# Three graph layers as one block: gathers written out, end rows gathered group by group behind the edges, the next layer's projection made while leaving

## The chip, the cores and the metric

The program runs on one core of one Trainium2 chip. The metric is device time in microseconds (us), the median of several runs; lower is better. A profiled execution of the same program gives the trace that is read below.

## The reference

A node table x of 3125 nodes by 128 features goes through four graph networks one after the other, over the same 100,000 edges (src, dst), sorted by dst. After each, x = layernorm(x + network(x)). The change touches the fourth, three layers of principal neighbourhood aggregation, with a self loop added to each node:

```
msg  = concat(h[src], h[dst]) @ Mw.T + Mb          # one message per edge
s1, s2 = segment_sum(msg, dst), segment_sum(msg * msg, dst)
mx, mn = segment_max(msg, dst), segment_min(msg, dst)
var  = relu(s2 / deg - (s1 / deg) ** 2);  std = sqrt(var + 1e-30)
agg  = concat(mx, mn, std, var)
u    = concat(h, agg, agg * logd / 4, agg * 4 / logd) @ Uw.T + Ub
u    = batchnorm(u * sqrt(1 / N))
h    = elu(layernorm(leaky_relu(u @ mix_w.T + mix_b) + h))
```

Since a message is a sum of a part of the source and a part of the target, the kernel projects every node once, P = h @ Mw_src.T, and takes maxima and minima over rows of P; the target's part is added afterwards. The third network and the second (attention over all nodes) come before and are nearly untouched.

## The kernel before

Engines: PE multiplies matrices, DVE and ACT work on vectors, POOL issues gathers (indirect DMAs), SP issues the other DMAs. Everything is float32. Nodes lie in 25 tiles of 128 (NT), in 7 groups of four tiles (NG, the last of one tile). Edges lie in 196 steps of 512 (GSTEPS, EI), four gathers of 128 rows each. For each layer, `principal_layer` (line 1884) opens three blocks one after the other; a block ends when every engine has reached its end, and the next starts together on all of them.

`enter_layer` (line 1237): PE makes three projections of h_t, group by group: P node by node (line 1262), then the target's part and the messages of the self loops (line 1264). ACT and DVE copy them out of PSUM in turn, and SP stores P to device memory (line 1297). The block ends when the stores have landed.

`extremes_and_sums` (line 1315): a loop over 7 spans of 7 turns of 4 steps (`steps`, line 1367). In each step POOL waits for an index tile that DVE copied (line 1477), adds two one-column tiles into a third (line 1404, an addition whose result nobody reads) and issues four gathers of P's rows into one of four buffers (line 1406). PE turns the rows (line 1455), DVE scans running maxima and minima with penalties that restart them at each target (line 1531), PE turns the results back (line 1418), ACT copies them out of PSUM (line 1578), and SP stores them to `extremes` in device memory (line 1588). Beside this PE sums the messages and their squares by target through the edge count matrix C (line 1448); at the end of a span DVE makes mean and variance, ACT the root, and PE the products with the weights (line 1424), which DVE adds into `update` (line 1515). The last span's products come after the loop. The block ends when all stores have landed.

`leave_layer` (line 1620): POOL gathers, for each node, the row of its last edge out of `extremes` (line 1661, 25 gathers). PE turns them group by group (line 1673), DVE takes maxima and minima with the target's part, PE multiplies (line 1683), DVE adds into `update` and takes the batch statistics. Then batch norm, the mixing product, the residual, the layer norm and the ELU, pipelined by groups, ending with DVE writing h_t (line 1805).

Semaphores order the work between engines. `s.at(n)` is a count from the start of the stage; `s.passed(n)` moves the start. In `attention` (line 975 on) SP loads 25 tiles of C into a ring of three (line 990), and in `prepare_layers` (line 1120) weights and per-node tables are made ready.

## Time and profile before

| | |
|---|---|
| median of 3 runs | 6308.8 us (6307.63 to 6309.9) |
| the profiled execution | 6311.06 us |
| its span | 6309.3 us |
| PE busy | 4358.8 us (69%) |
| DVE busy | 3813.8 us (60%) |
| ACT busy | 1978.5 us (31%) |
| POOL busy | 3122.9 us (49%) |
| moved by DMA | 1148.19 MB, mean 182 GB/s |

The span runs from the first to the last instruction; the time of the execution holds a little more. Busy time is that of instructions that compute or generate descriptors; waiting and branching don't count. The idle time that the profile gives for a group of instructions is that just ahead of them on their engine, with what ended it; "issue" means that it saw nothing that the engine waited for. PE means matrix multiplies and turnings, PEld the loads of weights for them.

### The profile page before, as it was taken

To read this page: it belongs to the slowest core of one execution; us is meant where nothing else is said; L and a number is where in the kernel's file an instruction comes from. 1 tells how busy PE (TensorE), PEld (TensorE's weight loads), DVE (VectorE), ACT (ScalarE), POOL (GpSimd) and SP (SyncE) were. 2 spreads that over 40 slices of the span, in tenths; PEclk is the share of its full clock that TensorE was granted. 3 is DMA by queue.
4 is the path that set the end of the run, shared out by engine and by line. 5 is a ranking of instruction groups with operands and counts; after the bars stand their busy time and mean duration, and the time that the engine had idled before them with its cause. 6 is when DMAs were issued, how large, how long until landed. Compare 5 with 4: busy or idle time off the path is not lost. (4 is left out here: it accounts for less than half of the span.)

```text
span 6309.3 us, 71860 instructions
## 1 busy us (share of the span) xinstructions
PE 4358.8 (69%) x18076; PEld 2507.0 (40%) x18077; DVE 3813.8 (60%) x4637; ACT 1978.5 (31%) x3489; POOL 3122.9 (49%) x3576
## 2 busy tenths in 40 slices
PE   5888768984007777766677776677777766776775
PEld 3444435552002222334444444444444434444443
DVE  7988752014999999423555554555555555555556
ACT  0122220002228888322333332333323223332332
POOL 5777751000000000005777776377777637777772
PEclk9999999995559999887889888888888888888887
DMA  2446568762321111346877776478787727787772
GB/s 57 130 147 183 179 195 268 276 233 83 116 91 61 51 61 51 137 155 201 249 240 245 245 247 185 123 244 250 244 248 241 221 86 244 246 249 245 243 249 60
DMA packets 716217, 1148.19 MB, mean 182 GB/s; under 512 B 74881, under 2 KB 570730, under 8 KB 696544
## 3 DMA queue, kind: packets, MB, share of 16 engines
q1 hardware_dynamic: 611536, 927.02, 43.8%
q0 software_dynamic: 104592, 220.10, 13.7%
q8 instruction: 41, 0.67, 0.0%
q14 instruction: 48, 0.39, 0.0%
HBM read 749.33 MB, written 397.49 MB: 182 GB/s over the span
## 5 line engine op out<-in xcount | busy, mean ns | idle before, releaser
L1406 POOL DMA_INDIRECT gathered<-P,gather_idx x2352 | 2237.3, 951 | 627.6 <-issue 575.7
L1531 DVE TENSOR_TENSOR_SCAN running<-pen_rows,running,ps 128x512 f32<-128x512 bf16 x1170 | 1434.0, 1267 | 3.1 <-issue 0.3
L1578 ACT COPY run_rows<-ps 128x512 f32<-128x512 f32 x1176 | 631.1, 588 | 2125.8 <-PE ps L1418 2122.5
L1448 PE MATMUL ps<-span_counts,powers 128*128 128x448 f32 x2100 | 1047.3, 628 | 39.1 <-DMA span_counts<-C 14.8
L1455 PE MATMUL ps<-ident,gathered 128*128 128x128 f32 x2352 | 424.6, 309 | 837.1 <-DMA gathered<-P,gather_idx 834.6
L1477 DVE COPY gather_idx<-src_cols 128x4 int32 (+1 forms) x600 | 114.7, 193 | 1337.3 <-PE ps L1455 1311.5
L1054 PE MATMUL ps<-gat_share,gat_message 128*32 128x400 f32 x1600 | 557.5, 502 | 524.1 <-ACT gat_message L997 524.1
L1455 PEld LDWEIGHTS ps<-ident,gathered 128*128 128x128 f32 x2352 | 300.8, 157 | 1214.2 <-DMA gathered<-P,gather_idx 1017.4
L1418 PE MATMUL ps<-ident,running 128*128 128x128 f32 x4704 | 739.1, 309 | 26.9 <-DVE running L1531 25.4
L313 POOL DMA_INDIRECT blocks_fetched<-unit_rows,step_block_index x496 | 642.4, 1295 | 216.3 <-issue 129.8
L1418 PEld LDWEIGHTS ps<-ident,running 128*128 128x128 f32 x4704 | 637.8, 161 | 43.8 <-issue 31.7
L590 PE MATMUL ps<-ring,stat 128*128 128x400 f32 x1600 | 548.8, 506 | 77.4 <-DMA ring<-A_blocks 48.2
L1448 PEld LDWEIGHTS ps<-span_counts,powers 128*128 128x128 f32 x2100 | 433.0, 229 | 313.6 <-issue 274.8
L1054 PEld LDWEIGHTS ps<-gat_share,gat_message 128*32 128x32 f32 x1600 | 168.2, 110 | 913.9 <-ACT gat_message L997 596.0
L1168 POOL MEMSET src_cols<- 128x16 int32 x1 | 0.1, 111 | 957.8 <-POOLq L697 957.8
L331 PE MATMUL ps_windows<-cells,rows 128*128 128x400 bf16 x992 | 332.4, 335 | 151.0 <-issue 120.4
L590 PEld LDWEIGHTS ps<-ring,stat 128*128 128x128 f32 x1600 | 308.4, 193 | 316.5 <-DMA ring<-A_blocks 39.7
L971 POOL PARTITION_ALL_REDUCE gat_best_all<-gat_best_all x1 | 0.4, 377 | 833.8 <-issue 833.8
L938 DVE CUSTOM_DVE_ANT_0 gat_best_junk<-gat_a_dst,gat_pen 128x3125 bf16<-128x3125 f32 x100 | 338.9, 3411 | 51.8 <-issue 51.8
L1041 DVE SCALAR_TENSOR_TENSOR gat_share<-gat_exp,ring 128x3126 f32<-128x3126 f32 x100 | 341.6, 3416 | 10.6 <-DVE gat_exp L1035 0.5
L333 PE MATMUL ps_windows<-blocks,lanes 128*128 128x400 bf16 x1488 | 333.8, 333 | 0.0
L333 PE MATMUL ps_windows<-blocks_fetched,lanes 128*128 128x400 bf16 x1488 | 332.7, 332 | 0.0
(301 smaller groups left out, 4758.6 us busy)
## 6 DMA issues: line engine op xcount, KB each, us to landing
extremes<-run_rows SPq DMA_DIRECT2D x588, 512.0 KB
pen_rows<-pens SPq DMA_DIRECT2D x294, 512.0 KB
ring<-A_blocks SPq DMA_DIRECT2D x75, 1600.0 KB, 8.0
span_counts<-C SPq DMA_DIRECT2D x525, 224.0 KB, 4.5
ring<-C SPq DMA_DIRECT2D x50, 1600.0 KB, 6.8
C<-stage_c SPq DMA_DIRECT2D x25, 1600.0 KB
A_blocks<-stage_a SPq DMA_DIRECT2D x25, 1600.0 KB
ring<-C SPq DMA_DIRECT2D x25, 1562.5 KB, 7.2
```

Of the source, the lines that this page charges most:

```text
L313: pool.indirect_dma_start(out=fetched[:, g % TURN * FETCHED + i, :], out_offset=None, in_=st["unit_rows"], in_offset=bass.IndirectOffsetOn ...
L333: last = pe.matmul(ps[:, bass.ds(at_blocks, BLOCK)], lanes[:, 1 + piece, slot, :], block, start=fresh and piece == 0, stop=True, skip_grou ...
L590: last = pe.matmul(banks(st)[:, c, :], stat[:, slot, :], ring[:, slot, c * CHUNK:(c + 1) * CHUNK], start=isinstance(t, int) and t == 0, st ...
L938: dve.tensor_tensor_reduce(out=junk[:, h, 0:N_NODES], in0=a_dst[:, h, 0:N_NODES], in1=pen[:, slot, 0:N_NODES], scale=1.0, scalar=-3e38, op ...
L1041: dve.scalar_tensor_tensor(share[:, par, 0:REAL], expd[:, par, 0:REAL], 1.0, ring[:, slot, 0:REAL], ALU.min, ALU.mult, accum_out=den[:, pa ...
L1054: last = pe.matmul(banks(st)[h * HD:(h + 1) * HD, c, :], message[:, h % 2, :], share[:, h % 2, c * CHUNK:(c + 1) * CHUNK], start=isinstanc ...
L1406: pool.indirect_dma_start(out=got[:, u, q, :], out_offset=None, in_=st["P"], in_offset=bass.IndirectOffsetOnAxis(ap=idx[:, u, q:q + 1], ax ...
L1418: last = pe.transpose(ps[:, BACK + 2 * parity + i, q * P:(q + 1) * P], run[:, parity, i, q * P:(q + 1) * P], st["ident"][:, :])
L1448: last = pe.matmul(ps[:, SUM + i, 0:SPAN], powers[:, u % 2, i, :], counts[:, u, :], start=start, stop=isinstance(turn, int) and turn == TU ...
L1455: last = pe.transpose(ps[:, IN + u % 2, q * P:(q + 1) * P], got[:, u, q, :], st["ident"][:, :])
L1531: last = dve.tensor_tensor_scan(run[:, u % 2, i, :], pen[:, half, i, u % 2 * EI:(u % 2 + 1) * EI], ps[:, IN + u % 2, :], start, ALU.add, op)
L1578: act.copy(rows[:, u, :, i, :], ps[:, BACK + 2 * (u % 2) + i, :].rearrange("p (q f) -> p q f", f=FEAT)).then_inc(s_rows.sem, 1)
```

## The change

It does six things.

- All three layers lie in one block, with one set of buffers; each stage hands its work to the next through semaphores.
- POOL's loop is written out: 784 gathers per layer, each with its own column of `src_cols` as index, so that DVE's index copies and POOL's spare addition go. Ahead of a step POOL waits until PE has turned the rows of the step four before.
- POOL gathers the end rows in groups right behind the last edge gather of the layer. For each group it reads a mark (a count of stores that covers the group's last edge, made once in `prepare_layers`), waits until all four store counters have reached it, does one addition on a one-column tile, and gathers. Only three groups are held at a time, in the memory of `p_n`; group k waits until PE has turned group k - 3.
- PE turns group 0 ahead of the last span's products, and DVE takes its extremes ahead of the last span's update.
- While a layer is left, PE projects P of the next layer, four groups (LAG) behind the transposes; ACT and DVE copy it out and SP stores it at the start of the next layer. POOL alone waits for these stores; the other two projections come after.
- Small buffers of the leaving stage lie in memory of the loop's buffers. So that no row of `extremes` is read before it was ever written, SP stores zeros over its last 64 x 128 rows once, during attention, between the ring's third and fourth load.

```diff
+                    for t in range(R):
+                        load(t, t, 0)
+                    sp.wait_ge(joined.sem, joined.at(4))
+                    sp.dma_start(st["extremes"][EP - TAIL * P:EP, :].rearrange("(c p) w -> p c w", p=P),
+                                 blank[:, :].unsqueeze(1).to_broadcast((P, TAIL, 2 * FEAT))).then_inc(params.sem, 16)
+                    for t in range(R, NT):
+                        load(t, t % R, t // R)
...
+                    sp.dma_start(marks_f[:, 0:whole], group_ends[:, :, GROUP * P - 1]).then_inc(s_marks, 16)
+                    sp.dma_start(marks_f[:, whole:NG], st["node_ends"][P + NP - 1:P + NP].rearrange("(a k) -> a k", a=1)).then_inc(s_marks, 16)
...
+def project_rows(nc, st, pe, par, k):
+    made = st["sig"]["used"]
+    bank = ENTER_BANKS[k]
+    for q, t in enumerate(group_tiles(k)):
+        last = pe.matmul(st["ps"][:, bank, q * P:(q + 1) * P], tile(st["h_t"], t), par.weight(0), start=True, stop=True)
+    last.then_inc(made.sem, 1)
...
+    @block.gpsimd
+    def _(pool):
+        pool.wait_ge(stored.sem, stored.at(16 * NG))
+        pool.memset(buf["update"][:, SPAN * SPANS:NP], 0.0).then_inc(signal(nc, st, "g_padded").sem, 1)
...
-                pool.memset(zeros[:, :], 0.0).then_inc(s_zero.sem, 1)
-                def gather(span, turn, u, step):
-                    pool.wait_ge(s_idx.sem, s_idx.at(step + 1))
-                    if not early(step, 1):
-                        pool.wait_ge(s_zero.sem, s_zero.at(step + 1))
-                    pool.tensor_tensor(spare[:, :], zeros[:, :], zeros[:, :], ALU.add).then_inc(s_zero.sem, 1)
-                    for q in range(TILES_IN):
-                        pool.indirect_dma_start(out=got[:, u, q, :], out_offset=None, in_=st["P"],
-                                                in_offset=bass.IndirectOffsetOnAxis(ap=idx[:, u, q:q + 1], axis=0)).then_inc(s_got[u].sem, 16)
-                steps(pool, gather)
+        for step in range(GSTEPS):
+            if step >= GU:
+                pool.wait_ge(s_turn.sem, s_turn.at(step - GU + 1))
+            for q in range(TILES_IN):
+                c = step * TILES_IN + q
+                pool.indirect_dma_start(out=got[:, step % GU, q, :], out_offset=None, in_=st["P"],
+                                        in_offset=bass.IndirectOffsetOnAxis(ap=st["src_cols"][:, c:c + 1], axis=0)).then_inc(s_got[step % GU].sem, 16)
...
-                    indices(step + GU, u)
...
-                for u in range(GU):
-                    sp.wait_ge(s_out[u].sem, s_out[u].at(16 * (GSTEPS // GU + 1)))
...
+        pool.wait_ge(s_powers.sem, s_powers.at(SPANS * NT))
+        pool.memset(buf["idle"][:, :], 0.0).then_inc(s_reached.sem, 1)
+        for k in range(NG):
+            if k >= held:
+                pool.wait_ge(s_turned.sem, s_turned.at(k - held + 1))
+            mark = pool.value_load(st["store_marks"][0:1, k:k + 1], min_val=32, max_val=16 * (GSTEPS // GU + 1))
+            for u in range(GU):
+                pool.wait_ge(s_stored[u].sem, mark + s_stored[u].at(0))
+            pool.wait_ge(s_reached.sem, s_reached.at(k + 1))
+            pool.tensor_tensor(buf["idle"][:, :], buf["idle"][:, :], buf["idle"][:, :], ALU.add).then_inc(s_reached.sem, 1)
+            pool.wait_ge(s_reached.sem, s_reached.at(k + 2))
+            for t in group_tiles(k):
+                pool.indirect_dma_start(out=ends[:, t % (held * GROUP), :, :].rearrange("p i f -> p (i f)"), out_offset=None, in_=st["extremes"],
+                                        in_offset=bass.IndirectOffsetOnAxis(ap=st["last_edge"][:, t:t + 1], axis=0)).then_inc(s_ends[k].sem, 16)
...
+        pe.wait_ge(s_scan.sem, s_scan.at(GSTEPS))
+        turn_ends(0)
+        tail["products"]()
+        pe.wait_ge(s_rows.sem, s_rows.at(2 * GSTEPS))
...
+            if after and k >= LAG:
+                next_rows(k - LAG)
...
+        dve.wait_ge(s_scan.sem, s_scan.at(GSTEPS))
+        extremes(0)
+        tail["update"]()
+        dve.wait_ge(s_padded.sem, s_padded.at(1))
...
-        for layer in range(LAYERS):
-            principal_layer(nc, st, layer)
+        principal_layers(nc, st)
```

`principal_layers` opens the block, allocates the buffers once, and calls `enter_layer`, `extremes_and_sums` and `leave_layer` for each layer in it; `tail["products"]` and `tail["update"]` are the last span's products and its two additions, which stood at the end of the loop before.

## Rows read from the trace of the kernel before

**Rows 1.** stages: us, then busy us (instructions) per engine, granted clock, DMA share, GB/s

```profile
2884.10:3885.60 1001.50, 697.83 (x3129) 460.04 (x3130) 541.23 (x653) 296.66 (x748) 789.27 (x979) 0.87 0.78 241
...
5164.40:6164.40 1000.00, 697.47 (x3134) 459.70 (x3135) 542.97 (x655) 298.00 (x754) 787.64 (x979) 0.87 0.79 244
6164.40:6283.70 119.30, 79.74 (x258) 42.38 (x256) 75.09 (x179) 30.60 (x58) 24.47 (x25) 0.81 0.16 42
```

**Rows 2.** POOL's groups by line: count | busy, mean ns | idle before, releasers

```profile
L1406 POOL DMA_INDIRECT gathered<-P,gather_idx x2352 | 2237.3, 951 | 627.6 <-issue 575.7 <-POOL spare L1404 36.4 <-DVE gather_idx L1477 12.0
L313 POOL DMA_INDIRECT blocks_fetched<-unit_rows,step_block_index x496 | 642.4, 1295 | 216.3 <-issue 129.8 <-PE ps_windows L333 62.9 <-POOLq L104 23.6
L1404 POOL TENSOR_TENSOR spare<-spare_zeros 128x1 f32<-128x1 f32 x588 | 126.1, 214 | 21.1 <-issue 10.4 <-DVE gather_idx L1477 0.5
L1661 POOL DMA_INDIRECT end_rows<-extremes,last_edge x75 | 73.0, 974 | 98.9 <-SPq L1656 77.0 <-issue 21.9
```

**Rows 3.** POOL's timeline inside a loop: start us, us, line, [idle before]

```profile
3614.54 0.94 POOL L1406 DMA_INDIRECT gathered<-P,gather_idx  x1 [0.30 <-issue]
3615.49 0.21 POOL L1404 TENSOR_TENSOR spare<-spare_zeros 128x1 f32<-128x1 f32 x1
3615.85 0.96 POOL L1406 DMA_INDIRECT gathered<-P,gather_idx  x1 [0.15 <-POOL spare L1404]
3617.11 0.95 POOL L1406 DMA_INDIRECT gathered<-P,gather_idx  x1 [0.30 <-issue]
```

**Rows 4.** waits in the three layers: us in total, times, longest

```profile
PE ps L1455 <- DMA gathered<-P,gather_idx: 793.6, 321, 7.0
```

**Rows 5.** timeline from the last edge gather of the last layer

```profile
6163.43 0.94 POOL L1406 DMA_INDIRECT gathered<-P,gather_idx  x1 [0.30 <-issue]
...
6178.33 1.02 PE L1424 MATMUL ps<-span_std,layer_w 128*128 128x448 f32 x2 [3.68 <-ACT span_std L1569]
...
6187.92 0.68 DVE L1515 SCALAR_TENSOR_TENSOR update<-ps,vecs,span_amplified 128x448 f32<-128x448 f32 x1 [1.72 <-PE ps L1424]
6189.77 0.94 POOL L1661 DMA_INDIRECT end_rows<-extremes,last_edge  x1 [25.40 <-SPq L1656]
...
6196.25 1.97 PE L1673 MATMUL ps<-ident,end_rows 128*128 128x128 f32 x8 [8.44 <-DMA end_rows<-extremes,last_edge]
...
6201.18 1.97 PE L1673 MATMUL ps<-ident,end_rows 128*128 128x128 f32 x8 [2.96 <-DMA end_rows<-extremes,last_edge]
...
6209.92 1.04 PE L1673 MATMUL ps<-ident,end_rows 128*128 128x128 f32 x8
```

**Rows 6.** PE's timeline later in a tail, two groups of four tiles

```profile
5075.85 1.04 PE L1673 MATMUL ps<-ident,end_rows 128*128 128x128 f32 x8
...
5081.88 1.04 PE L1673 MATMUL ps<-ident,end_rows 128*128 128x128 f32 x8
```

**Rows 7.** timeline from the second to the third layer

```profile
5142.43 0.89 DVE L1805 TENSOR_TENSOR h_t<-elu_power,p_n 128x512 f32<-128x512 f32 x2
...
5146.34 6.87 SPq L1297 DMA_DIRECT2D P<-p_n  x7
...
5164.39 0.96 POOL L1406 DMA_INDIRECT gathered<-P,gather_idx  x1 [0.36 <-issue]
```

**Rows 8.** timeline of the first layer's entry

```profile
2857.59 5.48 SPq L1297 DMA_DIRECT2D P<-p_n  x7
...
2883.75 0.18 POOL L1404 TENSOR_TENSOR spare<-spare_zeros 128x1 f32<-128x1 f32 x1 [10.42 <-issue]
```

**Rows 9.** SP's own waits in the three layers

```profile
SPq L1242 <- DMA P<-p_n: 4.3, 3, 1.4
```

**Rows 10.** what line 1404 issued on POOL's queue: ns, first and last start

```profile
L1404 POOLq MODIFY_POOL_CONFIG  x2: 16/16/16, 2873.3 to 2873.4; - x2
```

**Rows 11.** DMA queues from 100 to 900 us: packets, MB

```profile
q14 instruction: 5, 0.04, 0.0%
```

**Rows 12.** attention's ring loads: ns of issue, first and last start

```profile
L990 SPq DMA_DIRECT2D ring<-C x25: 327/328/426, 1862.4 to 2490.6; - x25
```

More of the change, by code:

```diff
@@ L1020, in _ @@
                     dve.memset(ring[:, :, N_NODES:REAL], 1.0).then_inc(joined.sem, 1)
-                    dve.wait_ge(joined.sem, joined.at(3))
+                    dve.memset(blank[:, :], 0.0).then_inc(joined.sem, 1)
+                    dve.wait_ge(joined.sem, joined.at(4))
                     def invert(n, par):
@@ new lines, in enter_layer, with target, copied, _ @@
+    pn, pt, qt = buf["p_n"], buf["p_t"], st["norm_work"]
+    def target(n):
+        i, k = divmod(n, NG)
+        return group((pn, pt, qt)[i], k), enter_bank(st, n, k)
+    def copied(n):
+        sem = (from_act, from_dve)[n % 2]
+        return sem.sem, sem.at(n // 2 + 1)
+    @block.tensor
+    def _(pe):
+        if par.layer == 0:
+            for k in range(NG):
+                project_rows(nc, st, pe, par, k)
+        for n in range(NG, 3 * NG):
+            i, k = divmod(n, NG)
+            if n >= 8:
+                pe.wait_ge(*copied(n - 8))
+            pe.matmul(enter_bank(st, n, k), par.weight(i - 1), group(ht, k), start=True, stop=True).then_inc(made.sem, 1)
@@ new lines, in _ @@
+    @block.scalar
+    def _(act):
+        for n in range(0, 3 * NG, 2):
+            act.wait_ge(made.sem, made.at(n + 1))
+            to, bank = target(n)
+            if n < 2 * NG:
+                act.copy(to, bank).then_inc(from_act.sem, 1)
+            else:
+                act.activation(to, bank, ACT.Identity, bias=par.vec("Mb")).then_inc(from_act.sem, 1)
+    @block.vector
+    def _(dve):
+        for n in range(1, 3 * NG, 2):
+            dve.wait_ge(made.sem, made.at(n + 1))
+            to, bank = target(n)
+            if n < 2 * NG:
+                dve.tensor_copy(to, bank).then_inc(from_dve.sem, 1)
+            else:
+                dve.tensor_scalar(to, bank, par.vec("Mb"), None, ALU.add).then_inc(from_dve.sem, 1)
@@ L1637, in leave_layer @@
-        low = sb("elu_low", [P, 2, GROUP * P])
-        power = sb("elu_power", [P, 2, GROUP * P])
-        stats, moments, scale, shift = st["norm_stats"], st["norm_moments"], st["norm_scale"], st["norm_shift"]
-        s_ends = [sem(f"ends{k}") for k in range(NG)]
-        s_turned, s_extreme, s_product, s_taken = (sem(n) for n in ("ends_turned", "extreme", "product", "product_taken"))
-        s_chain, s_batch, s_broot, s_affine, s_y, s_mixed, s_out = (sem(n) for n in ("chain", "batch_var", "batch_root", "affine", "y", "mixed", "mix_out"))
@@ L1874, in leave_layer @@
[L1874 to L1892 removed]
+            buf[name] = ctx.enter_context(nc.sbuf_tensor(name, shape, dt))
@@ new lines, in principal_layers @@
+        for name in ("p_n", "p_t", "update"):
+            sb(name, [P, NP])
+        sb("gathered", [P, GU, TILES_IN, FEAT])
+        sb("ahead", [P, GU])
+        sb("idle", [P, 1])
+        sb("pen_rows", [P, 2, 2, 2 * EI], BF16)
+        sb("running", [P, 2, 2, EI])
+        sb("run_rows", [P, GU, TILES_IN, 2, FEAT])
+        sb("span_counts", [P, GU, SPAN])
+        for name in ("mean", "square", "var", "std", "amplified", "attenuated"):
+            sb("span_" + name, [P, SPAN])
+        sb("extremes_weights", [P, 3, P])
@@ new lines, in principal_layers @@
+        sb("powers", [P, 2, 2, FEAT])
+        sb("batch_stats", [P, NG, 6])
+        sb("batch_cols", [P, 8])
+        pars = [Layer(st["layer_w"], st["vecs"], layer) for layer in range(LAYERS)]
+        with nc.Block() as block:
+            for par, after in zip(pars, pars[1:] + [None]):
+                enter_layer(nc, st, block, par, buf)
+                tail = extremes_and_sums(nc, st, block, par, buf)
+                leave_layer(nc, st, block, par, buf, tail, after)
+                tail["close"]()
```

971 lines of the change are left out of this document (471 added, 500 removed).

## The prediction

> **What bounds the kernel now.** I read the table of stages first, then POOL's groups by line, POOL's timeline, the waits, and last the timelines of the seams between stages.
>
> The change lies in the last half of the program: three layers, each with a loop over 196 steps of 512 edges. The table of stages gives 1001.50 us for the first loop and 1000.00 for the third [rows 1]; the second is alike. In a loop POOL is busy 789 of 1001.5 us, PE 698, DVE 541, and the DMA engines 0.78 of the time at 241 GB/s, so nothing looks full. POOL's groups say why POOL bounds all the same: 2352 gathers of 951 ns, and before them idle time of 627.6 us, of which 575.7 is "issue", time in which POOL waited for nothing that the profile shows [rows 2]. The timeline shows the pattern: a gather takes 0.95 us, the next one starts 0.30 later; at the seam of two steps the spare addition takes 0.21 and the gather behind it starts 0.15 later [rows 3]. So POOL never rests, a step costs about 5.1 us, and the others wait for it: PE stood 793.6 us on gathered rows [rows 4], over a quarter of the loops' 3000 us. What does not shorten POOL's own sequence is worth nothing inside a loop.
>
> Outside the loops the seams count. In the last layer POOL ends its last edge gather at 6164.37 and starts its first end-row gather at 6189.77 [rows 5]. Between the second and third layer the last piece of h_t is written at 5143.32 (5142.43 + 0.89) and the first edge gather starts at 5164.39 [rows 7].
>
> **The change, part by part.** The profiled execution took 6311.06 us, its span 6309.3 with 1.8 around it; the median of the runs is 6308.8, 2.3 lower. Savings are worked out in the profile and taken from the median.
>
> **1. Gathers written out.** Removed: the spare addition of every step, with POOL's waits on it and on DVE's index copy. Added: one wait per step on the PE turning of four steps back. Before, 784 gathers take about 1000 us. Afterwards I price a gather at 0.951 and a gap of 0.304 (21.9 us over the 72 gaps of the end rows, which are written out already [rows 2]): 784 x 1.255 = 984, so 16 to 17 a layer, 50 for three. The seam in the timeline says nearly the same: 1.31 us from the fourth gather's start to the next one's against 1.26 within a step [rows 3], 0.05 to 0.06 by 588 seams = 32, plus the longer spare additions (mean 214 ns). Bounds: 32, and 65 if every gather came down to 0.944. Does a satisfied wait cost POOL anything? Line 313 is written out with a wait before each group of four, and its 426 or so gaps called issue hold 129.8 us [rows 2], 0.305 each, seams whose wait was already satisfied among them. So I take nothing; were the wait to cost what the addition did, the 50 falls to about 5. The new wait should not bind: gathers run four steps, 20 us, ahead, and PE is waiting for them. The 588 index copies leave DVE, which is not late: nothing.
>
> **2. The loop's end.** Three block ends per layer go. Now, after the last edge gather, PE starts the last span's products at 6178.33, DVE writes the last span's update at 6187.92, waiting for PE, then comes the block end, then four gathers (5 us) and about 1.6 us until PE turns the first group at 6196.25 and the second at 6201.18 [rows 5]. After the change POOL goes on from its last edge gather; the rows of groups 0 to 2 arrive while PE and DVE finish, and PE turns group 0 ahead of the products. The second turning can then follow the last product at about 6187.8: 13.4 us earlier. The first group also took 8.74 us (6201.18 to 6209.92) where later ones take 6.03 [rows 5, 6]; PE had stood idle before it, and the stretch's granted clock is 0.81 against 0.87 in the loop [rows 1], a mixture of the two levels. Without the pause I give back 2.7. From then on PE's 6.03 per group sets the pace as before; POOL needs about 5 us of gathers and 2 of landing per group and has three in hand. Saving 16.1 a layer, 48 in all. Unseen before: reading the store mark into a register, a memset and an addition ahead of each group. There are about 4 us before PE wants group 0 (gathers from 6164.4, 5.0 to issue, 1.6 to land, 1.1 to turn, products at 6178.33: 6.2, less 2 that I reserve for these). Nothing is the low end; the high end is the longest unexplained POOL wait, 10.4 [rows 2], which would cost some 5 us a layer, 15 in all. I take nothing. Groups 5 and 6 wait for the last stores, but PE wants them 25 us later.
>
> One stall moves. In the first layer POOL waits 10.42 us before its first spare addition [rows 8], and just ahead of that wait its queue shows MODIFY_POOL_CONFIG [rows 10]. The first addition is now in the first layer's tail, so I charge the stall there: 10.4 less the slack of about 5 is 5 us, once. The Trainium skill, GPSIMD Engine Reference, section Instruction dispatch, says that the first call of a freshly loaded kernel costs about 6 us with no visible instruction; this trace has 10.4, and it decides. By the page's figure the move would be nearly free, and the sum 4 us better.
>
> **3. The entry.** P's rows are projected while leaving, PE going four groups behind the transposes, where it has pauses; three of DVE's copies still follow the last h_t (some 2 us, at the 0.68 of a pass of 448 columns [rows 5]), and SP's last store is under 1 us more (6.87 for seven [rows 7]). SP waited at most 1.4 us for the landing of such stores [rows 9]. So the first gather comes some 4.7 us after the last h_t instead of 21.1 [rows 7]: 16.4, twice. In the first layer the projection stays, but the gathers no longer wait for the other two projections and the block end: SP's last store is issued at 2863.07 (2857.59 + 5.48), lands at 2864.5, and the gather starts near 2864.8 instead of 2884.1 [rows 1, 8]: 19.3. Sum 52. Cover: the other projections now run beside the gathers. PE needs about 12 us for them and POOL would block only after four steps, 20 us; if PE were later than that, each us costs one. Low end 35 (stores landing 5 us later, three times), high end 57.
>
> **4. Ahead of the layers.** Two more small DMAs on SP in the preparation, 0.33 each by attention's loads [rows 12], whose chain of stores sets that block's end: 1 us lost. DVE's four tiny operations lie beside SP's broadcasts. The blank store in attention is 8.4 MB, some 35 us at the loop's 241 GB/s [rows 1]; 25 loads spread over 628 us [rows 12] are 26 us a tile and the load behind the blank is wanted two tiles later: nothing, at most 6 us once.
>
> Sum: 50 + 48 - 5 + 52 - 1 = 144. 6308.8 - 144 = 6164.8.
>
> **The rivals.** (a) *The wait takes the addition's place*: POOL pays about as much for a wait as for the addition. Line 313 speaks against it. The loop gives 5 instead of 50: 6210. (b) *The end rows come late*: marks, register reads, the moved stall or crowding delay group 0 in each layer, PE stands at the turning with the products queued behind it, and the tail gives nothing: 6308.8 - 96 = 6213. The slack of 4 us speaks against it. (c) *Slower: the long straight stream starves POOL.* A loop's instructions are fetched once, a written-out stream must be fetched all along beside DMA traffic of 0.78. From 100 to 900 us, while line 313 issued nearly all its 496 gathers, the instruction queue q14 shows 5 packets [rows 11], about one per 95 gathers, so 25 for 2352. If each stopped POOL for the 10.4 us of the one long unexplained wait, that is 260: 6425. It decides from 144 / 25 = 5.8 us a fetch. Against it: line 313's mean gap of 0.305 leaves no room for any stop. (d) *POOL is no longer the bound*, because the step meets DMA or PE. At 5.0 us instead of 5.1 that needs them full to 98%; PE is at 70%. I fold it into (a).
>
> **How the numbers follow.** Forecast 0.77, (a) 0.09, (b) 0.08, (c) 0.04, other 0.02. About 0.2% (13 us) is what a measurement of this kernel tells from no change. The forecast's own range: the loop's 32 to 65, 15 for POOL's unseen work, 17 on the entry and 6 for the blank store give 6141 to 6200, not all at once. To leave out no more than 2 in 10 the range reaches to (a) and (b): 6140 to 6213. Faster by over 0.2%: 0.77 + 0.09 + 0.08 = 0.94, less 0.01 for partial mixtures: 0.93; within: 0.03; slower: 0.04.
>
> **What would show it.** Right: 1.25 us between gathers across the seams of steps and a loop of about 984; first end-row gather within 3 us of the last edge gather; PE's second turning right behind the products; first gathers 5 us behind the last h_t. Wrong: gaps over 0.30 at the seams (a); PE waiting for end rows ahead of the products (b); rare long gaps in POOL (c); POOL waiting for PE's turning (d).

## The result: 6165.2 us, and where the time went

The changed kernel takes 6165.18 us (median of 4 runs, 6162.10 to 6168.32), the kernel before 6308.22 beside it (4 runs, 6301.43 to 6309.90). The ratio is 0.9774, with a 95% interval of 0.9761 to 0.9787: 143 us less, faster. The forecast was 6164.8.

The page of the profile after: span, busy time by engine, and two of its DMA queues.

```profile
span 6162.6 us, 68792 instructions
...
PE 4298.9 (70%) x18076; PEld 2478.1 (40%) x18077; DVE 3742.0 (61%) x4042; ACT 1977.6 (32%) x3489; POOL 2993.2 (49%) x3009
...
q0 software_dynamic: 104592, 220.10, 14.0%
...
q14 instruction: 62, 0.51, 0.0%
```

The share of no engine moved by more than a point, since busy times shrank along with the span (PE's by 59.9 us, POOL's by 129.7). What was saved is for the most part waiting, as the stages show. The table of stages after, with the columns of [rows 1]: the first and third loop, then the last tail.

```profile
2864.60:3845.80 981.20, 693.73 (x3154) 459.88 (x3153) 523.03 (x469) 302.35 (x766) 742.57 (x785) 0.88 0.81 249
...
5052.50:6033.30 980.80, 688.52 (x3144) 459.39 (x3142) 520.73 (x465) 301.34 (x764) 742.14 (x785) 0.89 0.81 248
6033.30:6162.60 129.30, 81.09 (x283) 45.47 (x283) 91.70 (x249) 37.21 (x72) 26.76 (x34) 0.78 0.19 55
```

A loop has 785 POOL instructions in place of 979 and takes 981 us in place of 1000. POOL's groups by line and its timeline at a seam of two steps, to be read beside [rows 2, 3]:

```profile
L1423 POOL DMA_INDIRECT gathered<-P,src_cols x2352 | 2228.3, 947 | 716.4 <-issue 689.1 <-PE ps L1471 27.1
L1691 POOL DMA_INDIRECT p_n<-extremes,last_edge x75 | 73.5, 980 | 24.2 <-issue 16.2 <-POOL idle L1688 7.7 <-DMA extremes<-run_rows 0.3
L1688 POOL TENSOR_TENSOR idle<-idle 128x1 f32<-128x1 f32 x21 | 4.8, 230 | 17.5 <-issue 10.9 <-PE ps L1703 6.0 <-POOL idle L1679 0.3
```

```profile
3599.97 0.94 POOL L1423 DMA_INDIRECT gathered<-P,src_cols  x1 [0.30 <-issue]
3601.22 0.94 POOL L1423 DMA_INDIRECT gathered<-P,src_cols  x1 [0.30 <-issue]
3602.47 0.94 POOL L1423 DMA_INDIRECT gathered<-P,src_cols  x1 [0.30 <-issue]
3603.71 0.94 POOL L1423 DMA_INDIRECT gathered<-P,src_cols  x1 [0.30 <-issue]
3604.96 0.94 POOL L1423 DMA_INDIRECT gathered<-P,src_cols  x1 [0.30 <-issue]
```

Five gathers stand 1.25 us apart; which of the gaps is the seam of two steps can't be seen any more. Over the three loops the gathers on both sides of a seam start 1.249 us apart on average, all others 1.253. The idle time put down to PE's turning, 27.1 us, is no waiting: it stands in gaps of the same 0.30. And the counterpart of [rows 4] has not fallen:

```profile
PE ps L1471 <- DMA gathered<-P,src_cols: 799.3, 353, 6.2
```

PE still waits as long for gathered rows as before, so POOL is still what bounds the loop, only with a shorter sequence. The timeline from the last edge gather of the last layer, the counterpart of [rows 5]:

```profile
6032.37 0.94 POOL L1423 DMA_INDIRECT gathered<-P,src_cols  x1 [0.30 <-issue]
...
6034.27 0.96 POOL L1691 DMA_INDIRECT p_n<-extremes,last_edge  x1 [0.49 <-POOL idle L1688]
...
6043.21 1.04 PE L1703 MATMUL ps<-ident,p_n 128*128 128x128 f32 x8
...
6047.22 1.15 PE L1440 MATMUL ps<-span_std,layer_w 128*128 128x448 f32 x2 [2.98 <-ACT span_std L1586]
...
6056.53 1.04 PE L1703 MATMUL ps<-ident,p_n 128*128 128x128 f32 x8
...
6056.81 0.68 DVE L1530 SCALAR_TENSOR_TENSOR update<-ps,vecs,span_amplified 128x448 f32<-128x448 f32 x1 [1.72 <-PE ps L1440]
...
6062.56 1.04 PE L1703 MATMUL ps<-ident,p_n 128*128 128x128 f32 x8
```

The first end-row gather starts 0.96 us behind the last edge gather, PE turns group 0 ahead of the products, and the second turning follows the products without a pause. The entry from the second to the third layer, the counterpart of [rows 7]:

```profile
5043.97 0.90 DVE L1850 TENSOR_TENSOR h_t<-running,p_n 128x512 f32<-128x512 f32 x2
5044.05 1.54 ACT L1310 COPY p_n<-ps 128x512 f32<-128x512 f32 x3
5044.64 5.28 SPq L1329 DMA_DIRECT2D P<-p_n  x7
5044.78 1.88 DVE L1320 COPY p_n<-ps 128x512 f32<-128x512 f32 x3
...
5052.18 0.15 POOL L1336 MEMSET update<- 128x64 f32 x1 [71.28 <-DMA P<-p_n]
```

POOL is released 7.3 us and gathers 7.6 us behind the last h_t (5044.87), in place of 21.1.

### The profile page after: what moved, and what is told of

It is laid out like the page before. It is cut to its first block and busy times, and to the rows that moved or that the text cites. A ratio compares the mean times of both kernels' runs of the same rounds, so it can differ in the third digit from the quotient of the medians.

```text
span 6162.6 us, 68792 instructions
## 1 busy us (share of the span) xinstructions
PE 4298.9 (70%) x18076; PEld 2478.1 (40%) x18077; DVE 3742.0 (61%) x4042; ACT 1977.6 (32%) x3489; POOL 2993.2 (49%) x3009
## 5 line engine op out<-in xcount | busy, mean ns | idle before, releaser
L1423 POOL DMA_INDIRECT gathered<-P,src_cols x2352 | 2228.3, 947 | 716.4 <-issue 689.1
L1464 PE MATMUL ps<-span_counts,powers 128*128 128x448 f32 x2100 | 1016.0, 612 | 33.9 <-ACT powers L1577 16.9
L1471 PE MATMUL ps<-ident,gathered 128*128 128x128 f32 x2352 | 421.2, 307 | 800.3 <-DMA gathered<-P,src_cols 799.3
L313 POOL DMA_INDIRECT blocks_fetched<-unit_rows,step_block_index x496 | 642.5, 1295 | 216.8 <-issue 129.8
L1434 PEld LDWEIGHTS ps<-ident,running 128*128 128x128 f32 x4704 | 632.9, 160 | 36.5 <-issue 26.6
L1464 PEld LDWEIGHTS ps<-span_counts,powers 128*128 128x128 f32 x2100 | 420.4, 223 | 297.5 <-issue 257.7
L383 ACT COPY stage_c<-ps_windows 128x400 f32<-128x400 f32 x200 | 98.5, 492 | 676.5 <-PE ps_windows L333 676.5
```

What stands on the lines that cost most here:

```text
L313: pool.indirect_dma_start(out=fetched[:, g % TURN * FETCHED + i, :], out_offset=None, in_=st["unit_rows"], in_offset=bass.IndirectOffsetOn ...
L1423: pool.indirect_dma_start(out=got[:, step % GU, q, :], out_offset=None, in_=st["P"], in_offset=bass.IndirectOffsetOnAxis(ap=st["src_cols"] ...
L1434: last = pe.transpose(ps[:, BACK + 2 * parity + i, q * P:(q + 1) * P], run[:, parity, i, q * P:(q + 1) * P], st["ident"][:, :])
L1464: last = pe.matmul(ps[:, SUM + i, 0:SPAN], powers[:, u % 2, i, :], counts[:, u, :], start=start, stop=isinstance(turn, int) and turn == TU ...
L1471: last = pe.transpose(ps[:, IN + u % 2, q * P:(q + 1) * P], got[:, u, q, :], st["ident"][:, :])
```

## The experiments

All stand on the changed kernel. The table gives the first edge gather of layer 1, the sum of the three loops (each from its first to the end of its last edge gather), the two stretches from there to the next layer's first edge gather, and the last tail to the end of the span, all in us from the traces; then the median of the runs and its ratio to the kernel before beside it, with the 95% interval. The first column also holds all that lies ahead of layer 1, which the edits (but for the one in the preparation) don't touch and which differs all the same: SP's first store of P stands between 2852.1 and 2861.2 us. So the stretches say more than medians do. From that store to the first gather it is 26.5 us before and 7.6 in most kernels, but 17.4 in e1_addition, 16.3 in e5_all_projected and 8.0 in e7_three_stores, whose edits reach into layer 1's entry. A stretch that no edit touches differs too: the second takes 109.5 to 113.1 us in the changed kernel, e1, e2 and e6. Most of that lies between the last edge gather and the last h_t (101.8 to 105.1); from the last h_t to the first gather it is 7.5 to 8.0.

| kernel | first gather | loops | stretches | last tail | median | ratio |
|---|---|---|---|---|---|---|
| before | 2884.1 | 2999.5 | 139.4, 141.3 | 144.9 | 6308.2 | |
| after | 2864.6 | 2944.2 | 114.1, 110.4 | 129.3 | 6165.2 | 0.9774 (0.9761 to 0.9787) |
| e1_addition | 2869.5 | 3001.3 | 110.5, 113.1 | 128.6 | 6222.3 | 0.9868 (0.9853 to 0.9883) |
| e2_copies | 2861.9 | 2947.2 | 113.2, 109.5 | 128.0 | 6159.5 | 0.9767 (0.9752 to 0.9782) |
| e3_ends_late | 2861.6 | 2946.8 | 133.4, 127.4 | 144.8 | 6215.9 | 0.9860 (0.9845 to 0.9875) |
| e4_project_late | 2865.5 | 2944.0 | 117.6, 114.7 | 128.9 | 6171.0 | 0.9783 (0.9768 to 0.9798) |
| e5_all_projected | 2869.1 | 2946.2 | 121.0, 116.6 | 129.8 | 6183.0 | 0.9801 (0.9786 to 0.9816) |
| e6_config_early | 2861.1 | 2943.4 | 110.1, 111.8 | 129.1 | 6158.3 | 0.9770 (0.9757 to 0.9783) |
| e7_three_stores | 2869.1 | 2942.9 | 112.3, 112.0 | 128.1 | 6162.5 | 0.9771 (0.9757 to 0.9784) |
| e9_three_gathers | 2860.1 | 2313.4 | 118.0, 115.2 | 133.9 | 5542.4 | one run |
| e10_copies_early | 2864.0 | 2943.5 | 109.9, 110.8 | 127.3 | 6155.2 | 0.9758 (0.9742 to 0.9774) |
| e11_copies_earlier | 2861.3 | 2940.2 | 110.4, 109.2 | 131.0 | 6152.8 | 0.9757 (0.9744 to 0.9770) |

### The loop: POOL's addition, or DVE's copies?

Two halves of what left the loop are put back, each alone. The first one, POOL's addition:

```diff
+        pool.memset(buf["zeros"][:, :], 0.0).then_inc(s_spare.sem, 1)
...
                 pool.wait_ge(s_turn.sem, s_turn.at(step - GU + 1))
+            pool.wait_ge(s_spare.sem, s_spare.at(step + 1))
+            pool.tensor_tensor(buf["spare"][:, :], buf["zeros"][:, :], buf["zeros"][:, :], ALU.add).then_inc(s_spare.sem, 1)
             for q in range(TILES_IN):
...
```

> The changed kernel with one thing put back: ahead of every step's four gathers POOL does the one-column addition again and counts it on a semaphore. The index copies on DVE stay away. Theory (the seam on POOL's own sequence was what the loops won): a seam costs about 0.37 us instead of 0.30 and the addition itself is sometimes lengthened, so the three loops go from 981, 982 and 981 us to 995 to 1000 each and the time from 6165 to about 6210 to 6220. Rival (the loops won because DVE's copies no longer lengthen POOL's gathers, and the seam is free): loops of 981 to 985, time about 6165 to 6175.

The second, DVE's copy of each step's indices, into a tile that nobody reads:

```diff
             dve.wait_ge(s_turn.sem, s_turn.at(step + 1))
+            dve.tensor_copy(buf["index_copy"][:, u, :], st["src_cols"][:, bass.ds(step * TILES_IN + GU * TILES_IN, TILES_IN)])
...
```

> The changed kernel with DVE's index copy (128 x 4 int32, SBUF to SBUF) put back in each step, into a tile that nobody reads; POOL has no addition and doesn't wait for it. Theory (POOL's seam): loops of 981 to 984 us each, mean gather 947 to 951 ns, time 6165 to 6175. Rival (the copies get in the way of POOL's gathers): loops of about 990 to 1000, mean gather above 951 ns, time above 6190.

POOL's timeline of the first at a seam, and POOL's groups of the second:

```profile
3602.50 0.94 POOL L1427 DMA_INDIRECT gathered<-P,src_cols  x1 [0.30 <-issue]
3603.45 0.21 POOL L1424 TENSOR_TENSOR spare<-zeros 128x1 f32<-128x1 f32 x1
3603.82 0.97 POOL L1427 DMA_INDIRECT gathered<-P,src_cols  x1 [0.15 <-POOL spare L1424]
```

```profile
L1423 POOL DMA_INDIRECT gathered<-P,src_cols x2352 | 2231.0, 949 | 716.6 <-issue 687.1 <-PE ps L1471 29.3
```

With the addition the loops are 57.1 us longer (3001.3 against 2944.2), as long as before the change, and the time, 6222.3, is a little above the 6210 to 6220 expected; with the copies they are 3.0 longer, one us a loop, and a gather takes 949 ns in place of 947. So all of the loop's gain is the addition on POOL. The typical seam of the first is 1.32 us against 1.25; by 588 seams that is 41 of the 57, and the rest are the longer additions and gathers, which the means hold (213 and 953 ns).

The median of the first rose by 57.1 as well, and that it is the same number is chance. POOL's first addition now stands in layer 1's entry again, with a pause ahead of it (more on it below), and the first gather comes 11.8 us behind SP's last store in place of 2.1:

```profile
2869.12 0.18 POOL L1424 TENSOR_TENSOR spare<-zeros 128x1 f32<-128x1 f32 x1 [9.51 <-issue]
```

Against these 9.7 us, the first stretch lost its pause (110.5 in place of 114.1) and SP's first store came 4.8 us earlier.

### The tail: rows that come early, or a block that doesn't end?

POOL starts on the end rows only when DVE has written the last update, and PE turns group 0 behind the products. The block ends that were removed stay removed.

```diff
...
         pool.wait_ge(s_powers.sem, s_powers.at(SPANS * NT))
+        pool.wait_ge(s_updated.sem, s_updated.at(1))
         pool.memset(buf["idle"][:, :], 0.0).then_inc(s_reached.sem, 1)
...
-        turn_ends(0)
         tail["products"]()
         pe.wait_ge(s_rows.sem, s_rows.at(2 * GSTEPS))
+        turn_ends(0)
...
-        extremes(0)
         tail["update"]()
+        dve.memset(buf["told"][:, :], 0.0).then_inc(s_updated.sem, 1)
         dve.wait_ge(s_padded.sem, s_padded.at(1))
+        extremes(0)
...
```

> The changed kernel, still one block, but POOL starts the end rows only when DVE has written the last span's update, and PE turns group 0 after the last products. Theory (the tail won because end rows arrive while PE and DVE finish the last span): PE's second turning comes some 13 us later again and the first group is slow again, 13 to 16 us a layer; in the first layer POOL's 8 us stall comes on top where it had cost 5 to 6. Time about 6165 + 42 to 50 = 6207 to 6215. Rival (the tail won because the block ends went, whose draining cost the time): at most 3 us a layer, time 6165 to 6175.

Its last tail, in the timeline:

```profile
6091.88 0.68 DVE L1530 SCALAR_TENSOR_TENSOR update<-ps,vecs,span_amplified 128x448 f32<-128x448 f32 x1 [1.72 <-PE ps L1440]
...
6092.81 0.10 POOL L1681 MEMSET idle<- 128x1 f32 x1 [23.58 <-DVE told L1794]
...
6094.35 0.96 POOL L1693 DMA_INDIRECT p_n<-extremes,last_edge  x1 [0.49 <-POOL idle L1690]
...
6100.99 1.94 PE L1705 MATMUL ps<-ident,p_n 128*128 128x128 f32 x8 [9.22 <-DMA p_n<-extremes,last_edge]
```

The stretches grow by 19.3 and 17.0 and the last tail by 15.5: 51.8, and the median by 50.7, both just above the 42 to 50 expected. The last tail has the length of before (144.8 against 144.9) though no block ends in it. The gain of the tail is that the rows arrive while PE and DVE finish; ending the block is worth no more than the hand-over in its place (from the end of the last update to the first end-row gather 1.17 us before [rows 5], 1.79 here). With the rows late PE stands idle 9.22 us and then turns at the lower clock: the granted clock, as a share of full speed, is 0.50 from 6100.99 to 6106.00, where the changed kernel has 1.00 from 6043.21 to 6047.22. What the early rows and the early turning of group 0 would give one without the other was not tried.

### The stall that moved

In the layer-1 tail of the changed kernel POOL waits 8.05 us ahead of its first addition, and PE 6.26 for group 0:

```profile
3845.76 0.12 POOL L1679 MEMSET idle<- 128x1 f32 x1
3853.93 0.18 POOL L1688 TENSOR_TENSOR idle<-idle 128x1 f32<-128x1 f32 x1 [8.05 <-issue]
3854.41 1.19 POOL L1691 DMA_INDIRECT p_n<-extremes,last_edge  x1 [0.29 <-POOL idle L1688]
...
3861.92 1.94 PE L1703 MATMUL ps<-ident,p_n 128*128 128x128 f32 x8 [6.26 <-DMA p_n<-extremes,last_edge]
```

Before, the same pause stood ahead of the first spare addition [rows 8, 10]. If it belongs to the first addition that POOL does in the program, an addition that nobody needs, done in the preparation, takes it along:

```diff
...
                 pool.memset(st["src_cols"][:, ET:ET + GU * TILES_IN], 0)
+                pool.memset(early_zero[:, :], 0.0).then_inc(s_early, 1)
+                pool.wait_ge(s_early, 1)
+                pool.tensor_tensor(early_sum[:, :], early_zero[:, :], early_zero[:, :], ALU.add)
```

> The changed kernel with one more addition of a one-column tile on POOL in the preparation of the layers, where POOL has nothing to do for 46 us. Theory (the 8.05 us that POOL stands ahead of its first addition in the first layer's tail is a one-time load for this operation, and it costs 5 to 6 us there): the stall moves to the preparation, is hidden there, and the stretch from the first layer's last edge gather to the second layer's first goes from 114.1 to about 108 to 110 us; time down 4 to 6 us. Rival (the first layer's stretch is longer than the second's 110.4 for another reason): stretch and time unchanged. Other rival: the load comes back in the tail or grows the preparation: time the same or longer.

The group of the early addition, then the layer-1 tail:

```profile
L1196 POOL TENSOR_TENSOR early_sum<-early_zero 128x1 f32<-128x1 f32 x1 | 0.2, 183 | 7.0 <-issue 7.0
```

```profile
3842.94 0.12 POOL L1685 MEMSET idle<- 128x1 f32 x1
3843.24 0.19 POOL L1694 TENSOR_TENSOR idle<-idle 128x1 f32<-128x1 f32 x1 [0.17 <-POOL idle L1685]
3843.92 0.96 POOL L1697 DMA_INDIRECT p_n<-extremes,last_edge  x1 [0.49 <-POOL idle L1694]
```

The pause goes with the addition (7.0 us in the preparation, where nothing waits for POOL) and the first stretch falls by 4.0, from 114.1 to 110.1; the second, which had no pause, is 1.4 longer. So the pause cost some 4 us, once: from the last edge gather to the last h_t layer 1 takes 105.8 to 107.6 us in the kernels that have the pause there (the changed one, e2, e4, e5) and 102.8 to 104.9 in those that have it elsewhere (e1, e6, e7, e10, e11). By the Trainium skill, GPSIMD Engine Reference, section Instruction dispatch, the first call of a freshly loaded kernel takes about 6 us with no visible instruction; these traces have 10.42, 9.51, 8.05 and 7.0 in four kernels, and they decide.

### The entry: what sets the first gather?

First, how much each of the two edits of the entry is worth. In the first of these kernels PE projects P on entering in every layer; in the second POOL waits for all three projections:

```diff
-        if par.layer == 0:
-            for k in range(NG):
-                project_rows(nc, st, pe, par, k)
+        for k in range(NG):
+            if par.layer > 0:
+                s_elu = signal(nc, st, "t_elu")
+                pe.wait_ge(s_elu.sem, s_elu.at(0))
+            project_rows(nc, st, pe, par, k)
...
-            if after and k >= LAG:
-                next_rows(k - LAG)
-        if after:
-            for k in range(NG - LAG, NG):
-                next_rows(k)
```

> The changed kernel, but PE projects P for the second and third layer only when the layer before has written all of h_t, as the first layer does; POOL, SP and the copies are as changed. Theory (projecting while leaving is worth what PE needs for it, less what the stores need anyway): the first gather of layers 2 and 3 comes 3 to 6 us later, 10.6 to 13.6 us behind the last h_t instead of 7.6, time 6165 + 6 to 12. Rival (the seven stores that SP issues at some 0.75 us each set the pace, so that the projection is hidden either way): at most 1 us an entry, time unchanged.

```diff
         pool.wait_ge(stored.sem, stored.at(16 * NG))
+        pool.wait_ge(from_act.sem, from_act.at(len(range(0, 3 * NG, 2))))
+        pool.wait_ge(from_dve.sem, from_dve.at(len(range(1, 3 * NG, 2))))
```

> The changed kernel, but POOL waits with a layer's first gather until ACT and DVE have copied out all three projections, as the end of the entry's block made it do. Theory (POOL bounds the loop from its first gather on, so each us that it starts later is a us of the kernel): first gather about 5 us later in layers 2 and 3 and 8 us later in layer 1, loops unchanged at 981, time 6165 + 15 to 20. Rival (PE starts the loop's work only after the projections anyway, so POOL's head start is lost again at its wait for PE's turning): the loops get shorter by as much as the start is later, time unchanged.

Projecting on entering lengthens the stretches by 3.5 and 4.3, waiting for the other projections by 6.9 and 6.2, and the loops of the second are no shorter (2946.2): a later start is not caught up. In layer 1, which the second kernel changes too, the first gather comes 10.7 us behind SP's last store in place of 2.1.

From the last h_t to the first gather an entry gained 13.1 and 13.5 us; measured in the same way the two edits give 9.5 and 9.9 if they add up. Some 3.5 remain for the end of the block, which was not tried alone. But 16.4 was forecast. The rows of the entry above show two possible causes: SP issues its seven stores at 0.75 us each (5.28), or the data is slow to land. Three larger stores tell them apart:

```diff
...
-        for k in range(NG):
-            sp.wait_ge(*copied(k))
+        for lo, hi in STORES:
+            for k in range(lo, hi):
+                sp.wait_ge(*copied(k))
+            a, b = GROUP * lo * P, min(GROUP * hi, NT) * P
...
+STORES = ((0, 2), (2, 4), (4, 7))
```

> The changed kernel with the addition in the preparation (as in the run before) and with P stored by three DMAs (groups 0 and 1, 2 and 3, 4 to 6) instead of seven. Theory (SP's issuing of seven stores at 0.75 us each sets when the gathers may start): the first gather of layers 2 and 3 comes 5 to 6.5 us behind the last h_t instead of 7.6, that of layer 1 comes 0 to 1 us earlier; with the stall hidden the time is 6165 - 6 to 10. Rival (the landing of the last store, 2.3 us, or the copies set it): entries unchanged, only the 5 us of the stall are won.

The stretches are 112.3 and 112.0, no shorter than the 110.1 and 111.8 of the kernel with the early addition, on which this one stands. SP's stores and POOL's release in its second entry:

```profile
5046.93 2.42 SPq L1336 DMA_DIRECT2D P<-p_n  x3
...
5054.84 0.15 POOL L1343 MEMSET update<- 128x64 f32 x1 [72.63 <-DMA P<-p_n]
```

SP was done issuing 3.1 us behind the last h_t in place of 5.1, and yet the first gather came 8.9 behind it in place of 7.6; 0.9 of that is a later start, since the first store waits for two copies. From SP's first store to POOL's release it took 7.9 us, and 7.5 in the changed kernel. The table of stages of the changed kernel for three of these microseconds says why (the last two columns are the DMA engines' share and GB/s):

```profile
5047.20:5048.20 1.00, 1.00 (x4) 0.49 (x3) 0.49 (x1) 0.34 (x1) 0.00 (x0) 1.00 1.02 293
5048.20:5049.20 1.00, 1.00 (x4) 0.46 (x3) 0.48 (x1) 0.24 (x1) 0.00 (x0) 1.00 0.99 287
5049.20:5050.20 1.00, 1.00 (x3) 0.38 (x2) 0.21 (x1) 0.59 (x1) 0.00 (x0) 1.00 0.97 286
```

The engines are full. P is 1.64 MB (six stores of 256 KB and one of 64), which at 288 GB/s takes 5.7 us, however many stores carry it. The Trainium skill, DMA: Bandwidth & Descriptors, section Specifications, has line rate from 512 bytes a transfer on, a fabric ceiling of 435 GB/s and a limit of about 358 GB/s for a core at the device memory; P's rows are 512 bytes long, and by these figures P would take an estimated 3.8 or 4.6 us. The trace has full engines at 286 to 293, below both, and it decides. Eight us later (5055.60 to 5057.60) the same engines, at shares of 1.02 and 1.03, move 387 and 398 GB/s, while SP loads C and penalties in packets of 1792 and 2048 bytes: what full engines move depends on the transfers, though whether on their length or their direction no run here shows.

If the rate sets it, stores that start earlier help, and only those. So three of the seven copies are made while the last h_t are still being written (on top of the early addition):

```diff
...
             if k >= 1:
                 exponential(k - 1)
+            for n in EARLY:
+                if after and n % 2 == 0 and k == 5 + n // 2:
+                    act.wait_ge(st["sig"]["used"].sem, st["sig"]["used"].at(n + 1))
+                    act.copy(group(p_rows, n), enter_bank(st, n, n)).then_inc(st["sig"]["from_act"].sem, 1)
...
             if k >= 1:
                 elu(k - 1)
+            if after and k == NG - 1:
+                dve.wait_ge(st["sig"]["used"].sem, st["sig"]["used"].at(2))
+                dve.tensor_copy(group(p_rows, 1), enter_bank(st, 1, 1)).then_inc(st["sig"]["dve"].sem, 1)
...
+EARLY = (0, 1, 2)
```

> Three of the seven copies of the next layer's P rows (groups 0 and 2 on ACT, group 1 on DVE) are made while the last h_t are still being written, so that SP can store them earlier; POOL's first addition stands in the preparation, as in e6. In the changed kernel the seven stores are issued from 5044.64 on and POOL is released at 5052.18, 7.5 us later; from 5047.2 to 5050.2 the DMA engines' share is 0.97 to 1.02 at 286 to 293 GB/s, and the seven stores are 1.6 MB, 5.6 us at 288 GB/s. With three stores in place of seven (e7) the release came 7.9 us behind the first issue too. Theory: the rate of the DMA engines sets the first gather, so it stands 7.5 us behind SP's first store, and stores that start some 2 us earlier release it some 2 us earlier: the two stretches between layers shrink from e6's 110.1 and 111.8 to about 109, the median by 2 to 4 us against e6's 6158. Rival: the last copy sets it, by the issue and the landing of the last store (5046.66 to 5052.18); the last copy is not earlier, and may be 0.5 later since ACT and DVE are held by the copies: stretches 111 to 112, no gain.

In the stretches neither came true: 109.9 and 110.8, a gain of 0.2 and 1.0 (the median, 6155.2, is 3 lower, but so little it can't tell). From the last h_t to the first gather it is 6.5 us in both, where the kernel with the early addition has 7.4 and 7.5. SP issued its first store 2.5 us ahead of the end of the last h_t, but the release came 8.7 behind that store. Three microseconds of its second entry show a hole:

```profile
5039.20:5040.20 1.00, 1.00 (x11) 1.00 (x10) 1.00 (x2) 0.49 (x2) 0.00 (x0) 1.00 0.83 248
5040.20:5041.20 1.00, 1.00 (x11) 1.00 (x10) 1.00 (x3) 0.58 (x1) 0.00 (x0) 1.00 0.00 0
5041.20:5042.20 1.00, 1.00 (x5) 0.53 (x4) 0.77 (x2) 0.27 (x1) 0.00 (x0) 1.00 0.77 222
```

The first group was moved, then nothing, since SP stores in order and group 1 was copied only at 5040.47, behind group 2. The last kernel copies group 1 one step of DVE's pipeline earlier:

```diff
-            if after and k == NG - 1:
+            if after and k == NG - 2:
```

> As e10, but DVE copies group 1 one step of its pipeline earlier, behind the h_t of group 4 instead of that of group 5. In e10 the stretches were 109.9 and 110.8, only 0.2 and 1.0 shorter than in e6: SP stores in order and waited for group 1's copy (ended 5040.47), and from 5040.2 to 5041.2 the DMA engines moved nothing, after 0.25 MB of the 1.6; the other 1.35 MB then ran from 5041.2 to 5046.5 at 284 GB/s. Theory (the DMA engines' rate sets the first gather, and e10 lost its lead in that hole): without the hole the 1.6 MB take 5.6 us from about 1 us behind the first store, the release comes some 7 us behind the first store instead of 8.7, and the stretches fall to 108 to 109.5. Rival (the last copy with its store's issue and landing sets it, some 4.9 us from the end of the last copy to the release in e10): the last copy is where it was, stretches 110 to 111.

SP's stores and POOL's release in its second entry, and one microsecond between them in the columns of the stages:

```profile
5032.73 6.15 SPq L1339 DMA_DIRECT2D P<-p_n  x7
...
5041.10 0.15 POOL L1346 MEMSET update<- 128x64 f32 x1 [70.62 <-DMA P<-p_n]
```

```profile
5035.70:5036.70 1.00, 1.00 (x9) 0.82 (x8) 0.55 (x2) 0.17 (x1) 0.00 (x0) 1.00 0.36 102
```

The first gather now comes 5.5 and 6.1 us behind the last h_t; in the kernel with the early addition it was 7.4 and 7.5. From the end of the last copy to the release it took 3.4 and 4.1 us, 5.0 and 4.9 with the hole, and 5.3 and 5.4 with all copies at the end: no fixed time behind the last copy, so the rival falls. The theory holds in the main, and was too high: the release came 7.7 and 8.4 us behind the first store and not 7, since a smaller hole is left while PE makes the last groups (the row above, share 0.36). In the stretches only the second shows the gain (109.2 against 111.8); the first is 110.4 against 110.1, where the rival had it, with the last h_t 2.1 us later behind the last edge gather, in work that the edit touches only with three copies of 0.6 us. Kernels without such copies differ there by as much (101.8 to 105.1 in layer 2); why is open.

Of the kernels here that do all the work this is the fastest, 6152.8 (5 runs, 6150.48 to 6154.43). Its interval overlaps that of the change, so the runs don't settle by how much it is better.

### How far the loop is bound by POOL

POOL gathers three tiles a step in place of four, from the fifth step on; all else stays.

```diff
-            for q in range(TILES_IN):
+            for q in range(TILES_IN if step < GU else TILES_IN - 1):
...
```

> The changed kernel with the fourth gather of each step left out from the fifth step on, so that a quarter of the edges' rows are stale: it leaves out a quarter of the gathering and nothing else. Theory (POOL alone bounds the loop): a step costs 3 x 1.25 = 3.75 us, a loop 740 us, time 6165 - 720 = 5445. Rival (PE or DMA is close behind): PE is busy 694 us of 981 in a loop and the DMA engines 0.81 of the time, of which the left-out gathers are a part; the loop stops shrinking at 780 to 860 us, time 5570 to 5800.

The loops fall to 772.0, 773.2 and 768.3, 3.93 us a step; at 1.252 a gather POOL alone would need some 741. The time, 5542.4, lies between the two expectations. The table of stages for its first loop, and two of its waits:

```profile
2860.10:3632.10 772.00, 617.78 (x3121) 413.31 (x3120) 514.98 (x460) 299.31 (x760) 559.47 (x593) 0.97 0.93 297
```

```profile
PE ps L1464 <- DMA span_counts<-C: 281.3, 243, 3.7
...
POOL gathered L1423 <- PE ps L1471: 132.1, 126, 3.5
```

PE's wait for gathered rows is down to 48.7 us from 799.3. POOL now waits for PE, PE waits for C, and the DMA engines are at 0.93: below some 3.9 us a step POOL is no longer the only bound. At 5.0 it is, so rival (d) had no say.

## Point by point

| term of the sum | forecast | measured in the traces |
|---|---|---|
| three loops | 50 (32 to 65) | 55.3 |
| three tails, with the moved stall | 48 - 5 = 43 | 12.3 + 17.5 + 15.6 = 45.4 |
| two entries | 32.8 | 13.1 + 13.5 = 26.6 |
| layer 1's entry, and all ahead of it | 19.3 - 1 = 18.3 | 18.9 + 0.6 = 19.5 |
| sum | 144 | 146.8 |

The spans differ by 146.7 (6309.3 less 6162.6), the medians by 143.0: the profiled execution of before lies 2.8 above its median, that of after (6164.42) 0.8 below its own. Tail and entry are parted at the end of the last h_t, layer 1's entry and what lies ahead at SP's first store of P.

**The loop** went as forecast, and 5 us better: a gather came to 0.947 + 0.305 = 1.252 and not 1.255, which is 982 a loop for the 984 priced, and the loops of before that it was set against average 999.8, 16 above 984 and 18.5 above the 981.4 that came. Reading the written-out end rows of before as the price of a seam [rows 2] was the step that carried it; the satisfied wait costs nothing, so rival (a) falls, and the addition put back costs 57.

**The tail** came as worked out. In the last layer the second turning stands 23.2 us behind the end of the last edge gather where it stood 36.8 [rows 5]: 13.6, forecast 13.4. The third stands 29.25 behind it in place of 45.55: 16.3, forecast 16.1, and the step from second to third is the 6.03 of [rows 6]: PE, which had stood idle ahead of the first two turnings, goes into the second without a pause, and the granted clock of this step is 1.00 in place of 0.69. Rival (b) happened once, in part, in layer 1, where the moved stall ate the slack. The forecast charged it 5, the run without it says 4. The 5 was a pause of 10.4 less a slack of 5; the pause was 8.05, and the slack the 4 that the forecast had worked out elsewhere.

**The entry** is where a term was mis-sized. "SP's last store is under 1 us more" and "SP waited at most 1.4 us for the landing" [rows 7, 9] were read from an entry where PE made the projections one by one, so that the stores were spread out (DMA share 0.65 from the first to the last of them). Made while leaving, all seven are copied within 2.6 us (5044.05 to 5046.66), and 1.64 MB then go through full DMA engines: 7.6 us to the first gather, not 4.7. The landing of the last of a spread-out row of stores is no price for the landing of the same bytes in one rush. It cost 3 us an entry, within the low end that was given (stores landing 5 us later; three times 5 off 52 is 37, not the 35 stated).

**The preparation and the blank store** are too small for the total, since what lies ahead of layer 1 differs by some 9 us between kernels, but the traces tell them apart. Attention's products run from 1877.1 to 2580.9 us before and from 1879.0 to 2582.5 after, 703.8 and 703.5 us: the blank store cost nothing. From POOL's fill of `src_cols` to SP's first store of P it is 38.8 us before (2818.8 to 2857.6) and 39.6 after (2817.3 to 2856.9): the preparation is 0.8 longer, forecast 1.

**Rival (c)** falls, though its fetches are there. In the whole program q14 had this before:

```profile
q14 instruction: 48, 0.39, 0.0%
```

It has 62 packets now, 14 more; from 3250 to 3840 us, inside the first loop, it had none before and has 3 now. But no gap between gathers in the three loops is over 0.32 us.

That the total is 0.4 us from the forecast is luck: loops and tails gave 8 more, entries 6 less, layer 1 one more, and the profiled executions lie 3.7 further apart than the medians.

## What to carry over

When one engine issues a long row of operations of fixed cost, price everything between two of them from a place in the same trace where it is already absent, and nothing else in the loop. Work that ends a stage is worth moving when its inputs are ready earlier: here rows that arrive during other engines' last products gave 16 us a layer, and the end of the block itself nothing beyond the hand-over in its place. And before pulling transfers together, divide their bytes by the rate of full DMA engines, since a landing time read from spread-out transfers doesn't hold for a rush.

## What the runs showed of the hardware

- Stores of rows of 512 bytes keep the DMA engines full (share 0.97 to 1.02) at 286 to 293 GB/s; with three stores in place of seven it was 275 to 295 (0.96 to 0.98).
- SP's issue of one such store took 0.36 us in most cases while the stores were spread out (layer 1's entry), and 0.65 in the median of the seven (up to 0.88) in the rush of the third layer's entry, while the engines were full.
- POOL's first addition of the program is preceded by 7 to 10 us in which it does nothing that the profile shows, wherever it stands (10.42 and 9.51 in layer 1's entry, 8.05 in its tail, 7.0 in the preparation).
- A register read, four waits against it and an addition ahead of a group of end rows cost POOL about 0.2 us at best: gathers on both sides of it start 1.44 us apart where others start 1.25, and 2.10 in the longest case without a wait for PE's turning of an earlier group, where the addition took 0.53 and the gather ahead of it 1.28.
